# A gated graph layer whose start is re-staged: x before the adjacency, on both DMA queues, and its rows four to a partition

## The chip, the cores and the metric

The program runs on one core of a Trainium2 chip. The metric is the time of the whole execution on the device in microseconds. Three runs of the kernel before took 927.2 us in the median (927.05 to 929.86); the profiled execution took 927.5 us, of which 925.7 us is the span from the first to the last instruction.

## The reference

```python
# x: 8192 x 128, adj: 8192 x 8192, all float32
agg = adj @ x
msg = relu(agg @ W_msg.T + b_msg)
gi = msg @ W_ih.T + b_ih ; gh = x @ W_hh.T + b_hh     # three gates of 128 columns each
r = sigmoid(i_r + h_r) ; z = sigmoid(i_z + h_z) ; n = tanh(i_n + r * h_n)
out = layernorm(x + (1 - z) * n + z * x)              # over the 128 columns
```

The 256 MiB of `adj` are read once; the product `adj @ x` is nearly all of the arithmetic.

## The kernel before

**Tiles, chunks, pieces.** The 8192 output rows are 16 *tiles* of 512 rows. A tile's slab of `adj` (512 x 8192) comes in 4 *chunks* of 4 MB. A chunk is four DMAs of 1 MB, one per band of 32 partitions: bands 0 and 1 are issued by SP, bands 2 and 3 by ACT, so two DMA queues share it. Chunks go to two slots of `raw` in turn (chunk q to slot q % 2). A chunk is 4 *pieces*; a piece holds 512 contraction rows for all 512 output rows.

**One piece.** DVE turns it (L277, a transpose in 32 x 32 blocks) into one of four slots of `turned`. ACT rounds three of its four 128-row blocks to the reduced format (`high`, L418), POOL (and for odd pieces partly DVE, L284) subtracts to get the remainder `low` (L528). PE multiplies: the fourth block as full float32 with `x_whole` (L575, two instructions), the three others as `high` with `x_low` and `x_high` (L580, L581) and `low` with `x_high` (L591). Semaphores order all this; each engine's instructions stand in the order in which they are written.

**Slots set the loads.** The next load into a slot of `raw` is issued by SP and by ACT when the four pieces of the chunk in it have been turned (`next_chunk`).

**The recurrent part.** During tile t the gates of tile t-1 run between the pieces (`gru`). The tile's own 512 rows of x come again as `rows` (L218, 256 KB), PE transposes them as four 128 x 128 blocks to `ps_h` (L609). At its end PE transposes the four blocks of `mixed`, a part of the tensor `work`, to `ps_m` (L642); there the block is the stationary operand and the identity streams. DVE takes the mean and variance (L335, L340), POOL does four small steps on 128 x 4 numbers (L538 to L547: add eps, power -1/2, negate the mean, multiply), ACT normalises (L465), SP stores 256 KB (L222; L226 in quarters for the last tile).

**The start.** x must be split once into `x_high`, `x_low` and `x_whole`. It is loaded into the upper half of `raw` (`x_stage`), that is into slot 1, so chunk 1 of tile 0 can be loaded only when all of x is split. SP issues x in quarters of four DMAs of 256 KB (L196), and the order on SP is quarter 0, its half of chunk 0, quarters 1 to 3. ACT loads the weights into slot 3 of `turned`, then its half of chunk 0. ACT makes `x_high` and `x_whole` (L391, L392), DVE `x_low` (L260); quarter q is split behind piece q-1 on both engines.

Of the kernel before, what the change touches and what calls it, by code (L numbers as in the profile page):

```python
# [5 lines left out]
def gated_graph_layer(nc, x, adj, w_msg, b_msg, w_ih, w_hh, b_ih, b_hh, out):  # L6
# [45 lines left out]
    CHUNK_INC = 16 * QUADS  # L52
    EPS = 1e-5
# [8 lines left out]
    rows_v = x.rearrange("(t h p) d -> t p h d", h=QUADS, t=TILES)  # L62
    out_v = out.rearrange("(t h p) d -> t p h d", h=QUADS, t=TILES)
# [9 lines left out]
    with ctx:  # L73
# [33 lines left out]
        eps = sb("eps", [P, QUADS])  # L107
        waited = sb("waited", [P, 1])
        zero = sb("zero", [P, QUADS])
# [28 lines left out]
        w_in = sem("w_in")  # L138
        x_high_done = sem("x_high_done")
        x_low_done = sem("x_low_done")  # L140
# [51 lines left out]
        def _(sp):  # L192
            def load_x(q):
                blocks = slice(q * BLOCKS // QUARTERS, (q + 1) * BLOCKS // QUARTERS)
                for h in (0, 2, 1, 3):
                    sp.dma_start(x_stage[LANES * h:LANES * (h + 1), blocks, :],  # L196
                                 x_v[h, :, blocks, :]).then_inc(x_in[q], 16)

            def await_split(q):
                sp.wait_ge(x_high_done, 2 * q)  # L200
                sp.wait_ge(x_low_done, q)
# [53 lines left out]
        def _(ve):  # L255
            def split_x(q):

                ve.wait_ge(x_high_done, 2 * q + 1)
                ts = slice(q * TILES // QUARTERS, (q + 1) * TILES // QUARTERS)
                nc.vector.tensor_tensor(x_low[:, ts, :], x_split[:, ts, 0:SPLIT * D], x_high[:, ts, :].bitcast(fp32),  # L260
                                        ALU.subtract).then_inc(x_low_done, 1)

            def turn(t, s, first):
                q, k = divmod(s, PIECES_CHUNK)
                if k == 0:
                    ve.wait_ge(raw_in[q % RAW], CHUNK_INC * (CHUNKS // RAW * t + q // RAW + 1))
                if first and s == RING - 1:
                    ve.wait_ge(w_turned, 1)
# [33 lines left out]
            def gru(u, s):  # L302
# [39 lines left out]
            nc.vector.memset(zero[:, :], 0.0).then_inc(consts_done, 1)  # L342
            nc.vector.memset(eps[:, :], 4 * EPS).then_inc(consts_done, 1)
            nc.vector.memset(minus_half[:, :], -0.5).then_inc(consts_done, 1)
            split_x(0)

            ve.wait_ge(w_done, 2)
            nc.vector.tensor_tensor(half_bias[:, 0:2], bias[:, B_IR:B_IR + 2], bias[:, B_HR:B_HR + 2],
                                    ALU.add).then_inc(bias_done, 1)
            nc.vector.tensor_copy(half_bias[:, 2:3], bias[:, B_HN:B_HN + 1]).then_inc(bias_done, 1)  # L350
            ve.wait_ge(w_high_done, 2)
            nc.vector.tensor_tensor(w_low[:, 0:3, :], ps_h[:, D:4 * D].rearrange("p (k d) -> p k d", d=D),
                                    w_high[:, 0:3, :].bitcast(fp32), ALU.subtract).then_inc(w_low_done, 1)
            nc.vector.tensor_tensor(w_low[:, 3:6, :], ps_m[:, 0:3 * D].rearrange("p (k d) -> p k d", d=D),
                                    w_high[:, 3:6, :].bitcast(fp32), ALU.subtract).then_inc(w_low_done, 1)
            ve.wait_ge(bias_done, 2)
            nc.vector.tensor_scalar(half_bias[:, :], half_bias[:, :], 0.5, None,
                                    ALU.mult).then_inc(bias_done, 1)
# [20 lines left out]
        def _(act):  # L379
            act.dma_start(w_rows[:, 0, :], w_msg).then_inc(w_in, 16)  # L380
            act.dma_start(w_rows[:, 1:4, :], w_ih.rearrange("(k e) d -> e k d", e=P)).then_inc(w_in, 16)
            act.dma_start(w_rows[:, 4:7, :], w_hh.rearrange("(k e) d -> e k d", e=P)).then_inc(w_in, 16)
            act.dma_start(bias_rows[0:1, :], b_msg.rearrange("(k e) -> k e", k=1)).then_inc(w_in, 16)
            act.dma_start(bias_rows[1:4, :], b_ih.rearrange("(k e) -> k e", e=P)).then_inc(w_in, 16)
            act.dma_start(bias_rows[4:7, :], b_hh.rearrange("(k e) -> k e", e=P)).then_inc(w_in, 16)

            def split_x(q):

                act.wait_ge(x_in[q], 16 * QUADS)
                ts = slice(q * TILES // QUARTERS, (q + 1) * TILES // QUARTERS)  # L390
# [301 lines left out]
```

## Time and profile before

| | before |
|---|---|
| median of 3 runs | 927.2 us |
| profiled execution | 927.5 us |
| its span | 925.7 us |
| mean granted TensorE clock | 0.979 of full speed |
| busy share of the span | PE 94%, POOL 84%, DVE 81%, ACT 61% |
| moved by DMA | 281.59 MB, mean 304 GB/s |

The profile is one execution. Busy time is the time in which an engine had an instruction; matmuls overlap each other, so a row's duration is longer than the step from one start to the next. Rows of the timeline give the start in us from the start of the span, the duration in us, and in brackets the idle time of the engine before the row and what ended it.

### The profile page before, as it was taken

The numbers are of one execution on the slowest core, as the hardware profiler recorded it, in microseconds if no ns is written. First come the engines' busy times: TensorE is split into PE (matmuls) and PEld (weight loads), VectorE is DVE, ScalarE is ACT, GpSimd is POOL, SyncE is SP. The second block draws the span as 40 slices with busy tenths as digits, with TensorE's granted clock in tenths as the row PEclk, the third lists the DMA queues.
The fourth block names the chain that finished last, engine by engine and source line by source line (L and its number), as shares of the span: only waits on it lengthen the run. The fifth ranks groups of instructions, "written<-read, shape, count | busy, mean of one in ns | idle before, by whom it ended". The sixth has DMA issues, their size and how long they took to land.

```text
span 925.7 us, 11834 instructions
## 1 busy us (share of the span) xinstructions
PE 865.9 (94%) x3272; PEld 608.9 (66%) x3272; DVE 753.4 (81%) x668; ACT 563.2 (61%) x589; POOL 777.0 (84%) x326
## 2 busy tenths in 40 slices
PE   0549999999999999999999999999999999999994
PEld 0326666677767777777777777777777767777772
DVE  1546878898978979888997979888998888899782
ACT  1424666666666666666766666667666666666662
POOL 0328889989998998989898998999899888989891
PEclk9859999999999999999999999999999999999997
DMA  9699999999999999999999999999999999999920
GB/s 269 114 284 313 334 304 307 331 342 350 295 318 347 314 342 314 338 303 330 323 350 344 318 302 323 330 317 350 348 306 349 276 348 311 335 323 329 340 76 22
DMA packets 161526, 281.59 MB, mean 304 GB/s; under 512 B 4967, under 2 KB 30446, under 8 KB 161518
## 3 DMA queue, kind: packets, MB, share of 16 engines
q1 hardware_dynamic: 92976, 146.81, 52.2%
q10 hardware_dynamic: 68542, 134.69, 45.1%
q8 instruction: 3, 0.05, 0.0%
q14 instruction: 5, 0.04, 0.0%
HBM read 277.29 MB, written 4.19 MB: 304 GB/s over the span
## 4 chain that ended last, share of the span: by engine, by line
PE 76%; DMA 13%; DVE 4%; ACT 2%; POOL 2%; issue 1%; SPq 1%; ACTq 0%; POOLq 0%; DVEq 0%
DMA raw<-in_adj 11%; PE ps_a L575 10%; PE ps_a L580 9%; PE ps_a L581 9%; PE ps_b L575 9%; PE ps_a L591 9%; PE ps_b L591 7%; PE ps_b L580 7%; PE ps_b L581 7%; DVE turned L277 2%; DMA raw<-in_x 2%; POOL low L528 2%; ACT high L418 1%; PE ps_m L630 1%; DVE x_low L260 1%
## 5 line engine op out<-in xcount | busy, mean ns | idle before, releaser
L528 POOL TENSOR_TENSOR low<-turned,high 128x1536 fp32r<-128x1536 f32 (+1 forms) x256 | 751.9, 2959 | 125.6 <-ACT high L418 69.7
L277 DVE STREAM_TRANSPOSE turned<-raw 128x2048 f32<-128x2048 f32 x256 | 580.0, 2290 | 127.3 <-DMA raw<-in_adj 112.8
L418 ACT ACTIVATE high<-turned 128x1536 fp32r<-128x1536 f32 x256 | 381.5, 1490 | 322.1 <-POOL low L528 153.1
L580 PE MATMUL ps_a<-high,x_low 128*128 128x512 f32 x384 | 203.8, 531 | 1.7 <-ACT high L418 1.6
L580 PE MATMUL ps_b<-high,x_low 128*128 128x512 f32 x384 | 201.5, 525 | 1.0 <-ACT high L418 1.0
L575 PE MATMUL ps_a<-turned,x_whole 128*128 128x512 f32 x256 | 134.8, 608 | 27.5 <-DVE turned L277 27.5
L581 PE MATMUL ps_a<-high,x_high 128*128 128x512 f32 x384 | 153.8, 401 | 0.0
L581 PE MATMUL ps_b<-high,x_high 128*128 128x512 f32 x384 | 151.1, 393 | 0.0
L575 PE MATMUL ps_b<-turned,x_whole 128*128 128x512 f32 x256 | 130.8, 592 | 1.3 <-DVE turned L277 1.3
L591 PE MATMUL ps_a<-low,x_high 128*128 128x512 f32 x384 | 110.2, 395 | 5.5 <-DVE low L284 5.5
L591 PE MATMUL ps_b<-low,x_high 128*128 128x512 f32 x384 | 109.1, 392 | 0.1
L580 PEld LDWEIGHTS ps_a<-high,x_low 128*128 128x128 f32 x384 | 73.7, 192 | 50.9 <-issue 26.7
L580 PEld LDWEIGHTS ps_b<-high,x_low 128*128 128x128 f32 x384 | 72.1, 188 | 45.6 <-issue 28.3
L581 PEld LDWEIGHTS ps_a<-high,x_high 128*128 128x128 f32 x384 | 74.1, 193 | 40.6 <-issue 28.6
L581 PEld LDWEIGHTS ps_b<-high,x_high 128*128 128x128 f32 x384 | 72.3, 188 | 40.7 <-issue 29.5
L591 PEld LDWEIGHTS ps_a<-low,x_high 128*128 128x128 f32 x384 | 72.9, 190 | 22.4 <-issue 6.1
L284 DVE TENSOR_TENSOR low<-turned,ps_high 128x512 fp32r<-128x512 f32 x128 | 83.4, 652 | 3.7 <-PE ps_b L591 3.1
L591 PEld LDWEIGHTS ps_b<-low,x_high 128*128 128x128 f32 x384 | 72.0, 188 | 16.6 <-POOL low L528 0.5
L425 ACT ACTIVATE ps_high<-high 128x512 f32<-128x512 f32 x128 | 77.3, 604 | 4.1
L575 PEld LDWEIGHTS ps_a<-turned,x_whole 128*128 128x128 f32 x256 | 49.0, 193 | 45.8 <-issue 26.9
L575 PEld LDWEIGHTS ps_b<-turned,x_whole 128*128 128x128 f32 x256 | 45.6, 189 | 10.2 <-issue 2.1
L465 ACT ACTIVATE work<-ps_m,shift,rstd 128x128 f32<-128x128 f32 x64 | 23.9, 453 | 6.0 <-POOL shift L547 6.0
(93 smaller groups left out, 473.5 us busy)
## 6 DMA issues: line engine op xcount, KB each, us to landing
raw<-in_adj SPq DMA_DIRECT2D x128, 1024.0 KB, 12.7
raw<-in_adj ACTq DMA_DIRECT2D x128, 1024.0 KB, 13.6
raw<-in_x SPq DMA_DIRECT2D x16, 256.0 KB, 7.3
rows<-in_x SPq DMA_DIRECT2D x16, 256.0 KB, 11.5
out<-work SPq DMA_DIRECT2D x15, 256.0 KB, 10.5
out<-work SPq DMA_DIRECT2D x4, 64.0 KB, 1.6
turned<-in_L_gnn_W_ih ACTq DMA_DIRECT2D x1, 192.0 KB
turned<-in_L_gnn_W_hh ACTq DMA_DIRECT2D x1, 192.0 KB
```

The source lines that it names most:

```text
L260: nc.vector.tensor_tensor(x_low[:, ts, :], x_split[:, ts, 0:SPLIT * D], x_high[:, ts, :].bitcast(fp32), ALU.subtract).then_inc(x_low_done, 1)
L277: nc.vector.transpose(dst, src).then_inc(piece_turned, 1)
L284: nc.vector.tensor_tensor(low[:, s % HALVES, (SPLIT - 1) * ROWS:], turned[:, s % RING, SPLIT - 1, :], ps_high[:, :], ALU.subtract).then_in ...
L418: nc.scalar.activation(high[:, s % HALVES, :], turned[:, s % RING, 0:SPLIT, :].rearrange("p b r -> p (b r)"), ACT.Copy).then_inc(high_done, 1)
L425: nc.scalar.activation(ps_high[:, :], high[:, s % HALVES, (SPLIT - 1) * ROWS:].bitcast(fp32), ACT.Copy).then_inc(high_copied, 1)
L465: nc.scalar.activation(y[:, h, :], ps_m[:, h * D:(h + 1) * D], ACT.Identity, bias=shift[:, h:h + 1], scale=rstd[:, h:h + 1]).then_inc(norm ...
L528: nc.gpsimd.tensor_tensor(low[:, s % HALVES, 0:n], turned[:, s % RING, :, :].rearrange("p b r -> p (b r)")[:, 0:n], high[:, s % HALVES, 0: ...
L575: nc.tensor.matmul(ps[:, :], x_whole[:, s, :], turned[:, s % RING, SPLIT, :], start=(s % (PIECES // 2) == 0), stop=False)
L580: nc.tensor.matmul(ps[:, :], x_low[:, s, b * D:(b + 1) * D], rhs, start=False, stop=False)
L581: last = nc.tensor.matmul(ps[:, :], x_high[:, s, b * D:(b + 1) * D], rhs, start=False, stop=False)
L591: last = nc.tensor.matmul(ps[:, :], x_high[:, s, b * D:(b + 1) * D], low[:, s % HALVES, b * ROWS:(b + 1) * ROWS], start=False, stop=stop a ...
L630: nc.tensor.matmul(ps_m[:, :], w_msg_t[:, :], agg, start=True, stop=True).then_inc(msg_mm, 1)
```

## The change

- All 16 DMAs of x are issued ahead of any of `adj`: SP issues bands 0 and 1 of each quarter, ACT bands 2 and 3. The weights move from ACT's queue to SP's, between quarters 1 and 2.
- Chunk 0 of tile 0 comes in two halves of columns (`load_half`, eight DMAs of 512 KB, runs of 1,024 bytes instead of 2,048), each with its own semaphore; pieces 0 and 1 wait for the first, 2 and 3 for the second.
- The split of x leaves ACT. DVE makes `x_high` and `x_whole` of all quarters and `x_low` of quarters 1 and 3 before its first piece; POOL makes `x_low` of quarters 0 and 2. SP issues its half of chunk 1 when the split is done; ACT does so behind the first piece's rounding.
- PE runs ten float32 matmuls on the weights (result unused) behind the weights' transposes; DVE turns piece 3 only after them, since the weights lie in its slot. The weights' preparation on DVE moves behind piece 2.
- Two of the four small norm steps (add eps, negate the mean) move from POOL to DVE.
- Each partition of `rows` and of the output now holds four consecutive rows of x (`(t p h)` instead of `(t h p)`): the load of `rows` and the store run over 2,048 contiguous bytes per partition instead of four times 512. To match, L609 writes its block to every fourth column of `ps_h`, and L642 reads every fourth column of `mixed` (a step of 16 bytes in both).

```diff
-    rows_v = x.rearrange("(t h p) d -> t p h d", h=QUADS, t=TILES)
-    out_v = out.rearrange("(t h p) d -> t p h d", h=QUADS, t=TILES)
+    rows_v = x.rearrange("(t p h) d -> t p h d", h=QUADS, t=TILES)
+    out_v = out.rearrange("(t p h) d -> t p h d", h=QUADS, t=TILES)
...
             load_x(0)
-            load_chunk(0, 0)
-            for q in range(1, QUARTERS):
-                load_x(q)
-            await_split(QUARTERS)
+            load_x(1)
+            sp.dma_start(w_rows[:, 0, :], w_msg).then_inc(w_in, 16)
...
+            load_x(2)
+            load_x(3)
+            load_half(0)
+            load_half(1)
+            await_split()
             load_chunk(0, 1)
...
             def split_x(q):
-                ve.wait_ge(x_high_done, 2 * q + 1)
...
+                ve.wait_ge(x_in[q], 16 * QUADS)
+                nc.vector.tensor_copy(x_high[:, x_tiles(q), :],
+                                      x_split[:, x_tiles(q), 0:SPLIT * D]).then_inc(x_high_done, 1)
+                nc.vector.tensor_copy(x_whole[:, x_tiles(q), :],
+                                      x_split[:, x_tiles(q), SPLIT * D:]).then_inc(x_whole_done, 1)
+                if low_by_vector(q):
...
-            split_x(0)
+            for q in range(QUARTERS):
+                split_x(q)
             for s in range(PIECES):
                 turn(0, s, True)
                 lows(0, s, True)
-                if s < QUARTERS - 1:
-                    split_x(s + 1)
+                if s == 2:
+                    prepare_weights()
...
+                    ve.wait_ge(moments_done, QUADS * (u + 1))
+                    nc.vector.tensor_scalar(var_eps[:, :], moments[:, :, 1], 4 * EPS, None,
+                                            ALU.add).then_inc(var_done, 1)
+                    nc.vector.tensor_scalar(minus_mean[:, :], moments[:, :, 0], -1.0, None,
+                                            ALU.mult).then_inc(mean_done, 1)
...
+                if s == 0:
+                    await_split()
+                    load_chunk(0, 1)
...
-                        last = nc.tensor.transpose(ps_h[:, h * P:(h + 1) * P], rows[:, h, :], ident[:, :])
+                        cols = ps_h[:, :].rearrange("d (p h) -> d h p", h=QUADS)[:, h, :]
+                        last = nc.tensor.transpose(cols, rows[:, h, :], ident[:, :])
...
-                        cols = slice(h * P, (h + 1) * P)
-                        last = nc.tensor.transpose(ps_m[:, cols], mixed[:, cols], ident[:, :])
+                        cols = mixed.rearrange("d (p h) -> d h p", h=QUADS)[:, h, :]
+                        last = nc.tensor.transpose(ps_m[:, h * P:(h + 1) * P], cols, ident[:, :])
...
+            for _k in range(WARM_UP):
+                last = nc.tensor.matmul(ps_z[:, :], ident[:, :],
+                                        w_rows[:, 0:PER, :].rearrange("p k d -> p (k d)"), start=True, stop=True)
+            last.then_inc(warmed, 1)
```

What SP issues first, before (`raw<-in_x` is x, `raw<-in_adj` a part of a chunk, `rows` tile 0's rows):

```order
L196 DMA raw<-in_x 32x16x128 x4
L206 DMA raw<-in_adj 32x16x512 x2
L196 DMA raw<-in_x 32x16x128 x12
L206 DMA raw<-in_adj 32x16x512 x2
L218 DMA rows<-in_x 128x4x128
```

And what SP issues first in the changed kernel (`turned<-in_L_gnn_...` are the weights and biases):

```order
L213 DMA raw<-in_x 32x16x128 x4
L255 DMA turned<-in_L_gnn_W_msg 128x128
L256 DMA turned<-in_L_gnn_W_ih 128x3x128
L257 DMA turned<-in_L_gnn_W_hh 128x3x128
L258 DMA turned<-in_L_gnn_b_msg 1x128
L259 DMA turned<-in_L_gnn_b_ih 3x128
L260 DMA turned<-in_L_gnn_b_hh 3x128
L213 DMA raw<-in_x 32x16x128 x4
L219 DMA raw<-in_adj 32x16x256 x4
L231 DMA raw<-in_adj 32x16x512 x2
L243 DMA rows<-in_x 128x512
```

SP's sixteen x DMAs have become eight (the other eight are the first that ACT issues), none stands behind a part of `adj` any more, and the last two `raw<-in_adj` of each list are chunk 1.

DVE at the start, before (behind the three memsets; `x_low` is the split, `turned<-raw` a piece, `half_bias` and `w_low` the weights' preparation):

```order
L260 TENSOR_TENSOR x_low<-raw,x_high 128x1536
L348 TENSOR_TENSOR half_bias<-bias 128x2
L350 COPY half_bias<-bias 128x1
L352 TENSOR_TENSOR w_low<-ps_h,w_high 128x384
L354 TENSOR_TENSOR w_low<-ps_m,w_high 128x384
L357 TENSOR_SCALAR half_bias<-half_bias 128x3
L277 STREAM_TRANSPOSE turned<-raw 128x16x4x32
L260 TENSOR_TENSOR x_low<-raw,x_high 128x1536
L277 STREAM_TRANSPOSE turned<-raw 128x16x4x32
```

DVE in the changed kernel, from quarter 1's split to piece 2 (`x_high` and `x_whole` are now made here):

```order
L292 CAST x_high<-raw 128x1536
L294 COPY x_whole<-raw 128x512
L298 TENSOR_TENSOR x_low<-raw,x_high 128x1536
L292 CAST x_high<-raw 128x1536
L294 COPY x_whole<-raw 128x512
L292 CAST x_high<-raw 128x1536
L294 COPY x_whole<-raw 128x512
L298 TENSOR_TENSOR x_low<-raw,x_high 128x1536
L319 STREAM_TRANSPOSE turned<-raw 128x16x4x32 x3
```

The split stands in one block ahead of the pieces, no longer between them, and the first three pieces stand together.

## Rows read from the trace of the kernel before

**Rows 1.** The page: the engines over the span, and the granted clock of PE in 40 slices.
```profile
PE 865.9 (94%) x3272; PEld 608.9 (66%) x3272; DVE 753.4 (81%) x668; ACT 563.2 (61%) x589; POOL 777.0 (84%) x326
PEclk9859999999999999999999999999999999999997
```

**Rows 2.** Timeline of PE: the first product of tiles 0, 1, 2, 3 and 15.
```profile
24.67 2.04 PE L575 MATMUL ps_a<-turned,x_whole 128*128 128x512 f32 x2 [12.89 <-DVE turned L277]
...
107.82 1.02 PE L575 MATMUL ps_a<-turned,x_whole 128*128 128x512 f32 x2
...
162.19 1.02 PE L575 MATMUL ps_a<-turned,x_whole 128*128 128x512 f32 x2
...
215.73 1.02 PE L575 MATMUL ps_a<-turned,x_whole 128*128 128x512 f32 x2
...
852.21 1.02 PE L575 MATMUL ps_a<-turned,x_whole 128*128 128x512 f32 x2
```

**Rows 3.** Two stretches: busy us per engine (instructions), granted clock, DMA share, GB/s.
```profile
110.00:163.00 53.00, 52.23 (x199) 36.02 (x198) 43.86 (x40) 32.70 (x36) 46.72 (x20) 1.00 1.02 310
322.00:375.00 53.00, 53.00 (x206) 37.67 (x206) 46.62 (x42) 34.59 (x36) 48.61 (x21) 1.00 1.02 332
```

**Rows 4.** Waits of DVE and of SP's queue: us in total, times, longest.
```profile
DVE turned L277 <- DMA raw<-in_adj: 112.8, 45, 11.8
...
SPq L201 <- DVE x_low L260: 17.8, 1, 17.8
```

**Rows 5.** Timeline of DVE: the first piece of chunks 1 to 6.
```profile
62.54 4.50 DVE L277 STREAM_TRANSPOSE turned<-raw 128x2048 f32<-128x2048 f32 x2 [11.75 <-DMA raw<-in_adj]
...
77.84 4.50 DVE L277 STREAM_TRANSPOSE turned<-raw 128x2048 f32<-128x2048 f32 x2 [5.24 <-DMA raw<-in_adj]
...
91.53 4.51 DVE L277 STREAM_TRANSPOSE turned<-raw 128x2048 f32<-128x2048 f32 x2 [3.63 <-DMA raw<-in_adj]
...
104.06 4.50 DVE L277 STREAM_TRANSPOSE turned<-raw 128x2048 f32<-128x2048 f32 x2 [1.86 <-DMA raw<-in_adj]
...
118.30 4.50 DVE L277 STREAM_TRANSPOSE turned<-raw 128x2048 f32<-128x2048 f32 x2 [3.58 <-POOL low L528]
...
131.81 4.51 DVE L277 STREAM_TRANSPOSE turned<-raw 128x2048 f32<-128x2048 f32 x2 [2.85 <-DMA raw<-in_adj]
```

**Rows 6.** Four stretches of the start, columns as in rows 3.
```profile
4.00:7.00 3.00, 0.00 (x0) 0.00 (x0) 0.00 (x0) 1.28 (x1) 0.00 (x0) 1.00 1.21 231
10.00:19.00 9.00, 1.78 (x8) 1.36 (x8) 2.99 (x6) 2.54 (x6) 0.00 (x0) 1.00 1.06 346
24.00:34.00 10.00, 5.05 (x9) 2.90 (x10) 5.78 (x3) 3.96 (x4) 3.46 (x1) 0.95 1.22 222
37.00:47.00 10.00, 4.88 (x14) 2.44 (x12) 6.99 (x3) 3.95 (x5) 3.95 (x2) 0.82 0.00 0
```

**Rows 7.** Split of x: the last `x_low`, and ACT's `x_high` by line (us, mean ns).
```profile
44.25 3.75 DVE L260 TENSOR_TENSOR x_low<-raw,x_high 128x1536 fp32r<-128x1536 f32 x1 [2.93 <-ACT x_high L391]
...
L391 ACT ACTIVATE x_high<-raw 128x1536 fp32r<-128x1536 f32 x4 | 5.9, 1478 | 4.4 <-DMA raw<-in_x 4.4
```

**Rows 8.** DMA issues of x: the page's line (count, KB, us to landing), SP's timeline.
```profile
raw<-in_x SPq DMA_DIRECT2D x16, 256.0 KB, 7.3
...
4.11 26.09 SPq L196 DMA_DIRECT2D raw<-in_x  x12
```

**Rows 9.** Timeline of PE: the recurrent part's transposes in tile 7.
```profile
411.18 0.60 PE L609 MATMUL ps_h<-ident,rows 128*128 128x128 f32 x4
411.62 1.02 PE L575 MATMUL ps_b<-turned,x_whole 128*128 128x512 f32 x2
...
414.55 0.60 PE L642 MATMUL ps_m<-ident,work 128*128 128x128 f32 x4
```

**Rows 10.** Timeline: one of POOL's norm steps at the end; a small DVE step.
```profile
921.29 0.20 POOL L544 TENSOR_TENSOR minus_mean<-zero,moments 128x4 f32<-128x4 f32 x1
...
14.04 0.16 DVE L357 TENSOR_SCALAR half_bias<-half_bias 128x3 f32<-128x3 f32 x1
```

More of the change, by code:

```diff
@@ L52, in gated_graph_layer @@
     CHUNK_INC = 16 * QUADS
+    HALF = COLS // 2
+    WARM_UP = 10
     EPS = 1e-5
@@ L138, in gated_graph_layer @@
         w_in = sem("w_in")
+        x_whole_done = sem("x_whole_done")
         x_high_done = sem("x_high_done")
-        x_low_done = sem("x_low_done")
+        x_low_done_ve = sem("x_low_done_ve")
+        x_low_done_pool = sem("x_low_done_pool")
+        half_in = [sem(f"half_in{k}") for k in range(HALVES)]
+        warmed = sem("warmed")
         piece_turned = sem("piece_turned")
@@ L193, in load_x, with load_half, await_split @@
             def load_x(q):
[L194 to L201, printed above, removed]
+                for h in SP_BANDS:
+                    sp.dma_start(x_stage[LANES * h:LANES * (h + 1), x_blocks(q), :],
+                                 x_v[h, :, x_blocks(q), :]).then_inc(x_in[q], 16)
+            def load_half(k):
+                cols = slice(k * HALF, (k + 1) * HALF)
+                for h in SP_BANDS:
+                    sp.dma_start(raw[LANES * h:LANES * (h + 1), 0, :, cols],
+                                 adj_v[h, 0, :, :, cols]).then_inc(half_in[k], 16)
+            def await_split():
+                sp.wait_ge(x_whole_done, QUARTERS)
+                sp.wait_ge(x_high_done, QUARTERS)
+                sp.wait_ge(x_low_done_ve, QUARTERS // 2)
+                sp.wait_ge(x_low_done_pool, QUARTERS // 2)
             def load_chunk(t, q):
@@ L345, in _ @@
-            split_x(0)
[L347 to L353, printed above, removed]
@@ L359, in _ @@
+            nc.vector.memset(eps[:, :], 0.0)
+            nc.vector.memset(minus_half[:, :], -0.5).then_inc(consts_done, 1)
+            for q in range(QUARTERS):
+                split_x(q)
             for s in range(PIECES):
@@ L379, in _, with load_x, load_half, await_split @@
         def _(act):
[L380 to L390, printed above, removed]
-                nc.scalar.activation(x_high[:, ts, :], x_split[:, ts, 0:SPLIT * D], ACT.Copy).then_inc(x_high_done, 1)
-                nc.scalar.activation(x_whole[:, ts, :], x_split[:, ts, SPLIT * D:], ACT.Copy).then_inc(x_high_done, 1)
+            def load_x(q):
+                for h in ACT_BANDS:
+                    act.dma_start(x_stage[LANES * h:LANES * (h + 1), x_blocks(q), :],
+                                  x_v[h, :, x_blocks(q), :]).then_inc(x_in[q], 16)
+            def load_half(k):
+                cols = slice(k * HALF, (k + 1) * HALF)
+                for h in ACT_BANDS:
+                    act.dma_start(raw[LANES * h:LANES * (h + 1), 0, :, cols],
+                                  adj_v[h, 0, :, :, cols]).then_inc(half_in[k], 16)
+            def await_split():
+                act.wait_ge(x_whole_done, QUARTERS)
+                act.wait_ge(x_high_done, QUARTERS)
+                act.wait_ge(x_low_done_ve, QUARTERS // 2)
+                act.wait_ge(x_low_done_pool, QUARTERS // 2)
             def load_chunk(t, q):
@@ L473, in copy_a @@
                     nc.scalar.activation(sum_a[:, :], ps_a[:, :], ACT.Copy).then_inc(a_copied, 1)
-            load_chunk(0, 0)
-            split_x(0)
+            for q in range(QUARTERS):
+                load_x(q)
+            load_half(0)
+            load_half(1)
             act.wait_ge(w_turned, 1)
@@ L531, in subtract_low, with split_low @@
                                         ALU.subtract).then_inc(low_done, 1)
+            def split_low(q):
+                pool.wait_ge(x_high_done, q + 1)
+                nc.gpsimd.tensor_tensor(x_low[:, x_tiles(q), :], x_split[:, x_tiles(q), 0:SPLIT * D],
+                                        x_high[:, x_tiles(q), :].bitcast(fp32),
+                                        ALU.subtract).then_inc(x_low_done_pool, 1)
             def gru(u, s):
                 if s == 13:
-                    pool.wait_ge(moments_done, QUADS * (u + 1))
-                    if not isinstance(u, int) or u:
-                        pool.wait_ge(normed, QUADS * u)
-                    nc.gpsimd.tensor_tensor(var_eps[:, :], moments[:, :, 1], eps[:, :],
-                                            ALU.add).then_inc(var_done, 1)
                     pool.wait_ge(var_done, u + 1)
@@ L548, in gru @@
                                             ALU.mult).then_inc(shift_done, 1)
-            pool.wait_ge(consts_done, 3)
+            for q in range(QUARTERS):
+                if not low_by_vector(q):
+                    split_low(q)
+            pool.wait_ge(consts_done, 1)
             for s in range(PIECES):
```

71 lines of the change are left out of this document (45 added, 26 removed).

## Prediction

> **What bounds the kernel now.** I read the page's busy shares first, then the timeline of PE for the first product of each tile, then two stretches, then the waits, and last the DMA rates of the start. PE is busy 94% of the span [rows 1]. Its tiles begin at 107.82, 162.19, 215.73 and so on to 852.21 us [rows 2]: from tile 3 to tile 15 that is 636.48 us, 53.04 us a tile, and in a stretch of it PE is busy 53.00 of 53 us at the full clock [rows 3]. So from tile 3 on PE sets the pace, and what is done on DVE, ACT and POOL there is covered as long as PE doesn't wait.
>
> The start is another matter. Tile 0 begins at 24.67 and tile 1 only at 107.82 [rows 2], 83.2 us for a tile that has no gates to compute; 30 us and more over a steady tile. Tiles 1 and 2 take 54.37 and 53.54 us, 1.8 us over the steady pace together. In these stretches DVE waits for `adj`: most of a total of 112.8 us in 45 waits [rows 4] has no cost later, but the first piece of chunk 1 comes only at 62.54 after 11.75 us of waiting [rows 5]. The cause is the split. Quarters 1 to 3 of x stand behind chunk 0 on one queue, where they move at 222 GB/s with PE and DVE mostly idle [rows 6]; the last is split at 44.25 + 3.75 = 48.0 us [rows 7], SP waits 17.8 us for that [rows 4], and from 37 to 47 us the DMA engines move nothing [rows 6]. Then chunks come as fast as DMA and slots allow: the first pieces of chunks 1 to 6 stand 15.30, 13.69, 12.53, 14.24 and 13.51 us apart [rows 5], against 53.04/4 = 13.26 us that PE wants. Nothing of the lost 30 us is ever regained. The chunk's arrival in tile 0 is therefore worth its full time at the end, and that is what I add up.
>
> **The start, step by step.** DMA begins to move at about 2 us (an estimate, from SP's x issues that follow each other up to 4.11 us [rows 8]).
> - x and weights. x is 16 x 256 KB = 4.19 MB [rows 8], the weights 0.46 MB by their shapes. With both queues on runs of 512 bytes the rate was 231 GB/s, with one 222 [rows 6]; I take 231: 4.65/0.231 = 20.1 us, all there at 22.1.
> - Chunk 0, 4.19 MB in runs of 1,024 bytes, a size no row shows. Bounds: 231 GB/s as for 512 bytes (18.1 us) and 346 as for 2,048 on both queues (12.1 us) [rows 6]. I take 14.5 us, between them: first half at 29.4, second at 36.6. The kernel before began its products at 24.67, so here tile 0 starts later, at some 32 us.
> - The split must keep up, or chunk 1 is not issued. No row shows these copies on DVE; ACT took 1.48 us for `x_high` [rows 7], so I price DVE's two copies at 2 us a quarter, between 1 and 4 (below for a copy that runs faster than ACT's, above when POOL works beside it, as the 3.75 us of `x_low` [rows 7] against a quiet DVE). The last quarter needs two copies and an `x_low`: 22.1 + 2 + 3.75 = about 28 us. Chunk 0 is still moving then until 36.6, so SP queues its half of chunk 1 with 8 us to spare. ACT issues its half behind the first piece's rounding, at about 29.4 + 2.3 + 1.5 = 33 us, 3 us to spare. Cover gone, a later split would cost its delay one for one. POOL's two `x_low` end before DVE's last.
> - ACT is held by its 12 issues at the start, as SP was for 26.09 us by its own 12 [rows 8]; ACT's next work is the weights' rounding, wanted by DVE behind piece 2 at about 39 us. No cost.
> - Chunk 1 follows without a gap at 346 GB/s: 36.6 + 12.1 = 48.7 us, against 62.54.
> - Chunk 2 needs piece 3 of chunk 0 turned. DVE turns piece 2 at 36.6, then prepares the weights (about 1.5 us, moved here), then piece 3, done at about 43 us: chunk 2 is queued 5 us before chunk 1 has landed. Three more chunks at 13.5 us, the mean of the last four distances in rows 5 (the 15.30 belongs to two chunks issued at once): chunk 4's first piece at 48.7 + 40.5 = 89.2 us, against 104.06. **Gain 14.9 us.**
> - Warm-up: ten float32 matmuls of two instructions, each pair 1.02 us at the full clock and 2.04 at half [rows 2], 10 to 20 us from some 17 us on, when the weights have landed and been transposed. At the worst end they end at 37, ahead of piece 3 (which waits for them) and 5 us after piece 0 could be multiplied; chunk 1 is 12 us away then, so nothing on the path. The granted clock of PE fell to 0.8 and 0.5 in the second and third slices [rows 1], the lower of the levels 1.2 and 2.4 GHz for part of them, yet tile 1 started 3.8 us after its chunk's first piece [rows 2, 5], so a slow clock in tile 0 had no price that reached tile 1. I give the warmer clock nothing.
>
> **The loop and the end.** `rows` and the stores become runs of 2,048 bytes: 0.26 MB each at 346 instead of 222 GB/s [rows 6], 0.42 us of DMA time saved twice a tile. Only where DMA is behind does it count; half of the 1.8 us that tiles 1 and 2 lose, 0.9 us. POOL loses two steps of 0.20 us, DVE gets two of 0.16 [rows 10]; DVE has 6 of 53 us free in the loop [rows 3], so nothing (without that cover 0.32 x 15 = 5 us). In the last tile the chain goes through these steps: the negation, 921.29 to the next step 0.28 us later [rows 10], runs beside the power. Gain 0.3 us.
>
> The transposes are the unknown. Four take PE from 411.18 to 411.62, 0.44 us [rows 9]; `L609` will write, `L642` will load as stationary operand, every fourth number. 15 tiles on the path have four of each: 30 x 0.44 = 13.2 us in all. No row has such a stride on PE. Bounds: nothing lost (less than nothing is excluded, the work being the same) to four times the step, as if the three numbers passed over cost as much as the one taken, 39.6 us more. I take nothing: the nearest row is the transpose itself.
>
> The Trainium skill speaks against it (Advanced Engine Details and Errata, Memory Cachelines): SBUF wants two hits on a 16-byte line, and any access pattern in PSUM that isn't contiguous slows matmuls significantly. No run here shows that yet. By the rule, if it means double, the sum would be 924; by the row, 911.
>
> **Sum**, against the profiled 927.5 us: 14.9 + 0.9 + 0.3 = 16.1, so 911.4; that execution stands 0.3 us above the median 927.2, so I forecast **911 us**. Its own range is 905 to 917: chunk 0's two rates give 2.4 us less or 3.6 more, the chunk distance and the split the rest.
>
> **Rivals.**
> 1. *Strided transposes slow PE.* PE has no slack in the loop [rows 3], so each 0.44 us step that grows counts 30 times. Doubled: +13.2, 924 us; four times: +39.6, 951 us. It decides from 2.2 times on, where the 16.1 us are used up. For it: the stride is in both, on the bounding engine. Against: half of each transpose (the load or the write) stays as it is, and the slower of the two may hide the other. Chance 0.16; of it 0.04 still faster, 0.03 the same, 0.09 slower.
> 2. *Two queues add up.* If x moved at 2 x 222 = 444 GB/s, it would be there 9.6 us sooner, and the start would gain 24.5 us; with tile 0's own work then in the way about 901 us. For: in rows 6 the one-queue stretch may have been bounded by its queue. Against: 231 with both [rows 6]. Chance 0.08.
> 3. *DMA sets the pace to the end.* If every chunk from the fourth on came 13.5 us after the one ahead, the last (59 distances on) would start at 885.7; before, it was at about 852.21 + 39.8 - 3.8 = 888.2. Gain 2.5: 925 us, no change. For: rows 5's distances are over PE's 13.26. Against: tiles 3 to 14 ran at 53.04 us with 332 GB/s and PE full [rows 2, 3]. Chance 0.06; 0.01 faster, 0.03 the same, 0.02 slower.
>
> **Chances.** The forecast has 0.70. Within 0.3% (2.8 us) is what a measurement here can't tell from no change. Faster: 0.70 + 0.08 + 0.04 + 0.01 = 0.83; same 0.06; slower 0.11. The range reaches to the second rival below and towards the doubled transposes above: 901 to 920.
>
> **What would show it.** Right: no idle DMA from 3 us on; x all there at 22, the first piece at 29 to 32, chunk 1's at 46 to 53, chunk 4's at 86 to 93, tile 1's first product some 15 us earlier and tiles of 53 us from then on. L609 and L642 still 0.44 us from the first to the product behind. Wrong: a gap in DMA before chunk 1 (the split is late); tiles of 54 us with PE full (transposes); tiles of 54 us with DVE waiting for `adj` (the third rival). If chunk 4 is early and tile 1 isn't, PE was behind, and tile 0 is bounded by something that I took for covered.

## The result, and the profile after

The changed kernel takes 918.53 us (median of 8 runs, 917.03 to 921.55) where the kernel before, on the same chip, takes 924.85 (8 runs, 923.66 to 929.86): a ratio of 0.9937, with a 95% interval of 0.9923 to 0.9951. It is faster, and inside the range of 901 to 920, though outside the 905 to 917 that the prediction gave its own sum; and the change is 6.3 us and not 16. The profiled executions are 927.5 and 917.8 us, with spans of 925.7 and 915.7; that of before lies in the upper part of its runs, so the traces differ by 10.0 us and the medians by less. The page after: the lines that answer to [rows 1], and the chain that ended last, by engine; behind them the chain of the kernel before.

```profile
PE 871.9 (95%) x3292; PEld 609.0 (67%) x3292; DVE 780.9 (85%) x705; ACT 552.3 (60%) x581; POOL 778.7 (85%) x296
PEclk9999999999999999999999999999999999999997
...
PE 59%; DVE 14%; POOL 12%; issue 6%; DMA 5%; SPq 2%; ACT 1%; DVEq 1%; POOLq 0%; ACTq 0%
```

```profile
PE 76%; DMA 13%; DVE 4%; ACT 2%; POOL 2%; issue 1%; SPq 1%; ACTq 0%; POOLq 0%; DVEq 0%
```

DVE is busy 27.5 us more than before, most of it in one step that is named below. POOL has not become lighter: it gave away two steps a tile, 6.5 us in all, and took over two `x_low` at the start, 7.1 us. DVE and POOL now hold 26% of the chain that ended last, where they held 6%. The timeline of PE for the first products of tiles 0, 1, 3 and 15, against [rows 2]:

```profile
31.54 1.19 PE L631 MATMUL ps_a<-turned,x_whole 128*128 128x512 f32 x1 [3.66 <-DVE turned L319]
...
91.91 0.70 PE L631 MATMUL ps_a<-turned,x_whole 128*128 128x512 f32 x1
...
200.64 0.59 PE L631 MATMUL ps_a<-turned,x_whole 128*128 128x512 f32 x1
...
843.36 1.02 PE L631 MATMUL ps_a<-turned,x_whole 128*128 128x512 f32 x2
```

The 10.0 us of the spans come apart here. Tile 1 begins 107.82 - 91.91 = 15.9 us earlier. From tile 1 to tile 15 it takes 751.45 us where it took 744.39: 7.1 us are given back, most of them spread over the loop (from tile 3 to tile 15 53.56 us a tile for 53.04). Behind tile 15's start 72.3 us are left for 73.5: 1.2 us gained. 15.9 - 7.1 + 1.2 = 10.0. The question for the experiments is the 7.1.

The start did what was forecast. DVE's timeline for the first pieces of chunks 0, 1, 2 and 4, against [rows 5]; then four stretches, columns as in [rows 3]:

```profile
29.08 4.50 DVE L319 STREAM_TRANSPOSE turned<-raw 128x2048 f32<-128x2048 f32 x2 [3.06 <-DMA raw<-in_adj]
...
50.86 4.50 DVE L319 STREAM_TRANSPOSE turned<-raw 128x2048 f32<-128x2048 f32 x2 [5.74 <-DMA raw<-in_adj]
...
63.30 4.51 DVE L319 STREAM_TRANSPOSE turned<-raw 128x2048 f32<-128x2048 f32 x2 [2.38 <-DMA raw<-in_adj]
...
89.54 4.50 DVE L319 STREAM_TRANSPOSE turned<-raw 128x2048 f32<-128x2048 f32 x2 [4.03 <-DMA raw<-in_adj]
```

```profile
10.00:19.00 9.00, 3.97 (x11) 2.61 (x12) 3.88 (x5) 1.61 (x2) 1.77 (x1) 1.00 1.20 280
22.50:27.50 5.00, 5.00 (x13) 2.09 (x11) 2.96 (x3) 0.00 (x0) 0.16 (x1) 1.00 1.10 347
31.00:37.00 6.00, 5.46 (x13) 3.41 (x14) 5.07 (x4) 3.70 (x4) 3.94 (x2) 0.72 1.10 210
...
322.00:375.00 53.00, 52.65 (x204) 37.36 (x203) 47.51 (x43) 33.51 (x36) 47.71 (x18) 1.00 0.97 322
```

The forecast was 29.4 us for chunk 0, 48.7 for chunk 1 and 89.2 for chunk 4. Runs of 1,024 bytes move at 347 GB/s, the upper bound of [rows 6] and not the middle that I took; from 31 to 37 us, though, only 210 GB/s move, and the two nearly cancel. In the loop (the last row) PE is busy 52.65 of 53 us where it was 53.00: it now waits. PE's largest new wait in the loop (us in total, times, longest), and then DVE's groups by line (us, mean ns), show for what:

```profile
PE ps_b L647 <- DVE low L326: 4.6, 13, 0.4
```

```profile
L384 DVE TENSOR_SCALAR var_eps<-moments 128x4 f32<-128x4 f32 x16 | 25.7, 1608 | 0.5
...
L386 DVE TENSOR_SCALAR minus_mean<-moments 128x4 f32<-128x4 f32 x16 | 2.5, 158 | 0.0
...
L380 DVE COPY waited<-eps 128x1 f32<-128x1 f32 x16 | 2.5, 154 | 0.5
```

Two operations alike, 128x4 with a constant, take 1,608 and 158 ns. The timeline of tile 8 tells them apart:

```profile
508.33 5.86 POOL L577 TENSOR_TENSOR low<-turned,high 128x1536 fp32r<-128x1536 f32 x2 [0.45 <-PE ps_b L647]
...
511.82 0.15 DVE L380 COPY waited<-eps 128x1 f32<-128x1 f32 x1
...
512.29 1.93 DVE L384 TENSOR_SCALAR var_eps<-moments 128x4 f32<-128x4 f32 x1
...
514.13 0.16 DVE L386 TENSOR_SCALAR minus_mean<-moments 128x4 f32<-128x4 f32 x1
514.20 2.30 DVE L319 STREAM_TRANSPOSE turned<-raw 128x2048 f32<-128x2048 f32 x1
...
516.38 0.40 PE L637 MATMUL ps_b<-high,x_high 128*128 128x512 f32 x1
516.43 0.65 DVE L326 TENSOR_TENSOR low<-turned,ps_high 128x512 fp32r<-128x512 f32 x1
...
517.13 0.53 PEld L647 LDWEIGHTS ps_b<-low,x_high 128*128 128x128 f32 x3 [0.79 <-DVE low L326]
517.13 0.98 PE L647 MATMUL ps_b<-low,x_high 128*128 128x512 f32 x3 [0.35 <-DVE low L326]
...
517.95 0.40 PE L654 MATMUL ps_r<-state_high,w_low 128*128 128x512 f32 x1
```

POOL's low part ends at 508.33 + 5.86 = 514.19; the step of `L384`, begun at 512.29, ends at 514.22, as if it had been held until POOL let go. It is so in all 15 tiles of the loop: the step ends 0.02 to 0.03 us behind one of POOL's low operations. In tile 14 it happened to begin only 0.3 us ahead of that end; there it took 0.31 us, and the tile 52.98. `L386` begins as POOL's operation ends and takes 0.16. The copy of one column, begun while POOL worked, took 0.15. Behind the long step, the turn of a piece and then DVE's remainder `L326` come late, and PE waits for that remainder: `L647` begins 0.75 us behind the product ahead of it, where it is 0.23 at the piece before (513.44 and 513.67), and its three products and their weight loads take 0.82 us to the next product for 0.70 there. Together that is 0.64 us, nearly all that tile 8 has grown by (53.59 us for 52.92).

### The profile page after: what moved, and what is told of

Read it like the earlier page. It is cut to its first block, busy times and chain, and to the rows that moved or that the text cites. A ratio compares the mean times of both kernels' runs of the same rounds, so it can differ in the third digit from the quotient of the medians.

```text
span 915.7 us, 11883 instructions
## 1 busy us (share of the span) xinstructions
PE 871.9 (95%) x3292; PEld 609.0 (67%) x3292; DVE 780.9 (85%) x705; ACT 552.3 (60%) x581; POOL 778.7 (85%) x296
## 4 chain that ended last, share of the span: by engine, by line
PE 59%; DVE 14%; POOL 12%; issue 6%; DMA 5%; SPq 2%; ACT 1%; DVEq 1%; POOLq 0%; ACTq 0%
POOL low L577 12%; PE ps_a L631 11%; PE ps_a L637 9%; PE ps_a L636 9%; DVE turned L319 9%; PE ps_a L647 8%; DMA raw<-in_adj 5%; PE ps_b L647 5%; PE ps_b L631 3%; PE ps_b L636 2%; PE ps_b L637 2%; DVE low L326 2%; PE ps_m L687 2%; DVE stats L377 1%; SPq L213 1%
## 5 line engine op out<-in xcount | busy, mean ns | idle before, releaser
L636 PE MATMUL ps_a<-high,x_low 128*128 128x512 f32 x384 | 201.2, 524 | 0.9 <-ACT high L469 0.9
L636 PE MATMUL ps_b<-high,x_low 128*128 128x512 f32 x384 | 198.5, 517 | 0.1
L637 PE MATMUL ps_a<-high,x_high 128*128 128x512 f32 x384 | 151.5, 394 | 0.0
L631 PE MATMUL ps_a<-turned,x_whole 128*128 128x512 f32 x256 | 132.6, 600 | 6.3 <-DVE turned L319 6.3
L647 PE MATMUL ps_b<-low,x_high 128*128 128x512 f32 x384 | 110.6, 396 | 4.6 <-DVE low L326 4.6
L647 PE MATMUL ps_a<-low,x_high 128*128 128x512 f32 x384 | 109.7, 394 | 4.5 <-DVE low L326 4.5
L636 PEld LDWEIGHTS ps_a<-high,x_low 128*128 128x128 f32 x384 | 72.6, 189 | 47.8 <-issue 25.2
L637 PEld LDWEIGHTS ps_b<-high,x_high 128*128 128x128 f32 x384 | 72.3, 188 | 38.2 <-issue 27.1
L647 PEld LDWEIGHTS ps_b<-low,x_high 128*128 128x128 f32 x384 | 71.1, 188 | 25.5 <-DVE low L326 10.2
L647 PEld LDWEIGHTS ps_a<-low,x_high 128*128 128x128 f32 x384 | 72.4, 189 | 21.1 <-issue 4.9
L326 DVE TENSOR_TENSOR low<-turned,ps_high 128x512 fp32r<-128x512 f32 x128 | 82.9, 648 | 2.3 <-PE ps_b L647 2.3
L591 POOL TENSOR_TENSOR rstd<-var_eps,minus_half 128x4 f32<-128x4 f32 x16 | 16.1, 1009 | 15.9 <-DVE var_eps L384 14.5
## 6 DMA issues: line engine op xcount, KB each, us to landing
raw<-in_adj SPq DMA_DIRECT2D x4, 512.0 KB, 14.9
```

The lines of the kernel that those rows point to most:

```text
L326: nc.vector.tensor_tensor(low[:, s % HALVES, (SPLIT - 1) * ROWS:], turned[:, s % RING, SPLIT - 1, :], ps_high[:, :], ALU.subtract).then_in ...
L591: nc.gpsimd.tensor_tensor(rstd[:, :], var_eps[:, :], minus_half[:, :], ALU.pow).then_inc(rstd_done, 1)
L631: nc.tensor.matmul(ps[:, :], x_whole[:, s, :], turned[:, s % RING, SPLIT, :], start=(s % (PIECES // 2) == 0), stop=False)
L636: nc.tensor.matmul(ps[:, :], x_low[:, s, b * D:(b + 1) * D], rhs, start=False, stop=False)
L637: last = nc.tensor.matmul(ps[:, :], x_high[:, s, b * D:(b + 1) * D], rhs, start=False, stop=False)
L647: last = nc.tensor.matmul(ps[:, :], x_high[:, s, b * D:(b + 1) * D], low[:, s % HALVES, b * ROWS:(b + 1) * ROWS], start=False, stop=stop a ...
```

## The experiments

Each ratio is to the kernel before, run beside the experiment on the same chip: its median was 924.98 us for the first four experiments, 924.60 for the next four and 924.28 for the last two. The diffs leave out semaphore waits and increments; `...` stands for code that is not shown.

**The norm steps back on POOL**, and nothing else undone:

```diff
-nc.vector.tensor_scalar(var_eps[:, :], moments[:, :, 1], 4 * EPS, None, ALU.add)
-nc.vector.tensor_scalar(minus_mean[:, :], moments[:, :, 0], -1.0, None, ALU.mult)
...
+nc.gpsimd.tensor_tensor(var_eps[:, :], moments[:, :, 1], eps[:, :], ALU.add)
...
+nc.gpsimd.tensor_tensor(minus_mean[:, :], zero[:, :], moments[:, :, 0], ALU.subtract)
```

> The changed kernel with all four small norm steps back on POOL; all else as changed. Theory A (one DVE step that waits for POOL): in the trace of the changed kernel the eps step on DVE takes 1.6 us in the mean, ends 0.02 us behind a POOL subtraction each time, and holds up the remainder of piece 13, for which PE waits; tiles 2 to 13 take 53.6 us, and 52.98 in the one tile where the step happened to meet no POOL subtraction. So tiles of 52.9 us again, 13 x 0.65 = 8.5 us less than the changed kernel: about 910 us, 0.984 of before. Theory B (the transposes with a stride of four slow PE): no change against the changed kernel, 918 us, 0.994 of before. Theory C (DMA sets the pace): as B.

915.18 us (910.58 to 918.23), ratio 0.9899 (0.9870 to 0.9929). In its trace (span 910.2) most tiles take 52.9 to 53.0 us again, as theory A has it; a few take 53.5 to 54.1, and DVE waits for `adj` 108.7 us in all, where it is 100.5 with single columns (the third experiment). Its runs are spread over 7.7 us; the fastest fits A, the median lies between. Moving the steps away gains, but not all that I expected.

**The layout and the transposes as before**, the norm on DVE:

```diff
-rows_v = x.rearrange("(t p h) d -> t p h d", h=QUADS, t=TILES)
+rows_v = x.rearrange("(t h p) d -> t p h d", h=QUADS, t=TILES)
...
-cols = ps_h[:, :].rearrange("d (p h) -> d h p", h=QUADS)[:, h, :]
-last = nc.tensor.transpose(cols, rows[:, h, :], ident[:, :])
+last = nc.tensor.transpose(ps_h[:, h * P:(h + 1) * P], rows[:, h, :], ident[:, :])
```

(and `out_v` and `L699` alike)

> The changed kernel with the rows and the output laid out as before (512-byte runs, contiguous transposes); the norm steps stay on DVE. Theory A: the transposes cost at most the 0.03 us a tile that the step behind L699 has grown by, so 918 us within 1.5 us, tiles of 53.6 us. Theory B: tiles of 52.9 us, about 910 us, 0.984 of before. Theory C: slower than the changed kernel, as 0.8 us more DMA time a tile are needed.

920.16 us (917.68 to 921.05), ratio 0.9946 (0.9925 to 0.9967); tiles of 53.6 us as in the changed kernel. The strided transposes are not where the 7.1 us went.

**Single columns**: each of the two steps as four steps of 128x1.

```diff
-nc.vector.tensor_scalar(var_eps[:, :], moments[:, :, 1], 4 * EPS, None, ALU.add)
+for h in range(QUADS):
+    nc.vector.tensor_scalar(var_eps[:, h:h + 1], moments[:, h, 1:2], 4 * EPS, None, ALU.add)
```

(`minus_mean` alike)

> The changed kernel with the two DVE norm steps written as four and four steps of one column (128x1) each. Theory A, narrower: the 128x4 step runs in a form that needs what POOL holds during a subtraction, and a 128x1 step does not, as the 128x1 copy beside it takes 0.15 us with POOL busy or not. Then eight steps of 0.15 us or less each, in all about 0.6 us of DVE for the 1.8 us now, tiles of 52.9 to 53.1 us, 910 to 913 us, 0.984 to 0.987 of before. Theory A, wider (any such step waits for POOL): the first of the eight takes 1.6 us and the time stays at 918 us or grows by 0.5 us a tile. Theory B: 918 us or more.

909.66 us (908.60 to 911.72), ratio 0.9844 (0.9821 to 0.9867). DVE's groups of this kernel by line, and the stretch that stands above for the changed kernel:

```profile
L385 DVE TENSOR_SCALAR var_eps<-moments 128x1 f32<-128x1 f32 x64 | 5.4, 147 | 0.5
L388 DVE TENSOR_SCALAR minus_mean<-moments 128x1 f32<-128x1 f32 x64 | 5.2, 144 | 0.0
```

```profile
322.00:375.00 53.00, 53.00 (x206) 37.74 (x205) 48.23 (x51) 34.43 (x36) 48.17 (x19) 1.00 1.00 327
```

Eight steps of 0.15 us take the place of two, beside a POOL that works as before, and PE is full again; its wait for `L326` at this place is down to one of 0.4 us. 116 of the 128 steps lie wholly inside one of POOL's low operations, and none takes more than 0.155 us. The same work on the same engine at the same place gains 8.9 us: it was neither DVE's load nor the place, but what an operation of four columns waits for. This version beats both kernels.

**The kernel before, with only the two steps moved to DVE** (the edit is the first one's, the other way round):

> The kernel before with nothing but the two norm steps moved to DVE. Theory A: tiles of 53.6 us from tile 2 on, so 13 x 0.65 = 8.5 us slower, less the few tenths that its DMA waits hide already (tiles of 53.64 with a DMA wait exist before as well): 930 to 933 us, 1.006 to 1.009 of before. Theories B and C: no change, 924.5 us, within 0.2%.

933.93 us (931.48 to 934.45), ratio 1.0094 (1.0073 to 1.0115): by itself this part of the change costs 9.0 us. The step there, by line:

```profile
L342 DVE TENSOR_SCALAR var_eps<-moments 128x4 f32<-128x4 f32 x16 | 25.6, 1601 | 0.5
```

The next six stand on the kernel with single columns. **Mixing weights prepared behind the split**, when POOL has nothing to do:

```diff
+            prepare_weights()
             for s in range(PIECES):
...
-                if s == 2:
-                    prepare_weights()
```

> The kernel with single columns (909.66 us), and the mixing weights are prepared on DVE right behind the split of x, while POOL has nothing to do, instead of behind piece 2. Theory A (an operation of DVE on more than one column, or with two inputs, that starts beside a running operation of POOL ends with it): the comparison of 2 columns and the scaling of 2 columns, 2.2 and 2.5 us beside POOL's low part, take 0.16 us each, as in the kernel before the change; piece 3 is turned some 4 us earlier (about 38.4 us for 42.3) and chunk 2 is asked for at about 41 us for 44.6. The time falls by 0 to 4 us: by 4 if chunk 2's own issue sets the arrival of chunk 4, by 0 if the queues are full until then, which the chunks 12 to 14 us apart at some 350 GB/s speak for; 908.5 us is expected. Rival: the two operations are slow in themselves in this place; then they take 2 us there too, and the first piece is turned 4 us later.

909.78 us (908.57 to 911.77), ratio 0.9837 (0.9818 to 0.9855). DVE's timeline of the changed kernel, with POOL's row, and then of this one:

```profile
33.06 9.25 POOL L577 TENSOR_TENSOR low<-turned,high 128x1536 fp32r<-128x1536 f32 x3 [10.40 <-ACT high L469]
...
36.76 2.16 DVE L391 TENSOR_TENSOR half_bias<-bias 128x2 f32<-128x2 f32 x1
...
39.83 2.51 DVE L400 TENSOR_SCALAR half_bias<-half_bias 128x3 f32<-128x3 f32 x1
42.26 2.30 DVE L319 STREAM_TRANSPOSE turned<-raw 128x2048 f32<-128x2048 f32 x1
```

```profile
25.80 0.16 DVE L393 TENSOR_TENSOR half_bias<-bias 128x2 f32<-128x2 f32 x1
...
26.86 0.16 DVE L402 TENSOR_SCALAR half_bias<-half_bias 128x3 f32<-128x3 f32 x1
```

2.16 and 2.51 us become 0.16 and 0.16. In the changed kernel the scaling ends at 42.34 us, 0.03 behind POOL's last operation of the row: the same holding, and it meets an operation with two inputs too. SP asks for chunk 2 at 39.24 us and not at 44.77, but the chunk comes at 62.25 instead of 63.03 and chunk 4 at 88.12 instead of 88.54: the DMA engines were full from 39 to 62 us (DMA share 1.04, 320 GB/s), and the time is the same.

**Plain layout**, as in the second experiment:

> The kernel with single columns (909.66 us), and rows and output are laid out as before the change: runs of 512 bytes, transposes that write and read 128 columns side by side. Theory A with a small worth of the layout, from the run that undid it beside the slow norm (920.16 for 918.53 us): x comes about 1 to 2 us later, chunk 4 with it, and the time is 911 us (910 to 912.5). Rival (transposes at a distance of 4 columns cost PE time in every tile): 16 tiles by 0.1 us and more, and the plain layout is faster, 908 us or less.

909.99 us (907.36 to 910.63), ratio 0.9833 (0.9814 to 0.9853). Neither the 1.3 us that theory A wanted nor the rival's gain: with the norm mended, the layout is worth nothing that these runs can tell.

**No warm-up of PE** (the loop of `L710` left out, whose products nothing uses; piece 3 then waits for the weights' transposes alone):

> The kernel with single columns (909.66 us) without the matmuls that keep PE at work until the split is done. Theory A: tile 0's steps wait for chunks of the matrix (6 to 14 us apart), so PE's clock in the first 5 to 10 us is covered by those waits: 0 to +1 us, the first product of tile 1 within 0.5 us of 91.5 us. Rival: the warm-up is worth what the clock loses, at half the clock twice the time of the first products, and nothing behind takes it back: +2 to +4 us.

910.86 us (908.36 to 914.67), ratio 0.9854 (0.9829 to 0.9878). Its first product of tile 0 is at 31.38 and that of tile 1 at 92.62 us, 1.1 later than with it; but the kernel with the early weights, which has the warm-up, begins tile 1 at 92.48 too. The median is 1.2 us up, inside the spread. The rival's 2 to 4 us are not there; whether the warm-up is worth one is open.

**Chunk 0 whole** in place of halves (`load_half(0)`, `load_half(1)` become `load_chunk(0, 0)` on both queues, and the pieces' waits follow):

> The kernel with single columns (909.66 us), and chunk 0 is loaded whole on the two queues in place of halves. Theory A: chunk 0's first piece comes at some 34 us instead of 29.1 (1 MB and then another on the same queues at 350 GB/s, 3 us each, and the half's own 2 to 3 us), but chunk 4's arrival is set by the sum of the bytes, and tile 1's first product stays within 1 us of 91.5: 0 to +1 us in the time. Rival: each chunk waits for a buffer that the pieces of the one before give free, so a chunk 0 that is turned 4 us later sets every chunk behind it 4 us later: +3 to +5 us, and tile 1's first product at 95 us.

917.85 us (917.06 to 919.93), ratio 0.9925 (0.9909 to 0.9941): 8.2 us lost, more than either theory had. The first piece comes at 37.76 us and not at 29.00, tile 1 begins at 101.42 and not at 91.52. The DMA queues from 18 to 24 us (packets, MB, share), first of the changed kernel, where ACT's queue (q10) had gone on to the halves and SP's (q1) still had x to bring, then of this one:

```profile
q10 hardware_dynamic: 1142, 1.12, 64.8%
q1 hardware_dynamic: 1147, 0.76, 47.4%
```

```profile
q10 hardware_dynamic: 659, 1.27, 82.3%
q1 hardware_dynamic: 660, 0.33, 29.3%
```

Each queue gets as many packets, and a packet is one run here, so the queue with the longer runs gets the more bytes. Part of the 0.76 MB is already chunk 0, so the price for x shows better from 18 to 21 us, when SP's queue still carries x in both kernels: it moves 0.30 MB beside runs of 1,024 bytes and 0.17 beside runs of 2,048, about 100 and 57 GB/s. The split ends 4.3 us later (SP asks for chunk 1 at 30.42 instead of 26.09). The Trainium skill (DMA: Bandwidth & Descriptors, Queues, rings and completion order) has each DMA engine go round the queues that it has work for, one packet of several descriptors at a time. These rows agree in that the counts are equal; how many runs one turn takes they don't show.

**Chunk 0 whole, and ACT asks for chunk 1 before the first piece** and not behind its conversion, to price the other part of the 8.2 us:

```diff
+            await_split()
+            load_chunk(0, 1)
             for s in range(PIECES):
...
-                if s == 0:
-                    await_split()
-                    load_chunk(0, 1)
```

> The kernel with chunk 0 whole (917.85 us, 8.2 us over that with halves), and ACT asks for its half of chunk 1 as soon as x is split (about 30.5 us for 40.25). Theory A (two causes: x's last quarters on SP's queue move at 55 GB/s beside runs of 2,048 bytes on ACT's, at 102 to 151 beside runs of 1,024, as if each queue got as many packets, which makes the split 4.3 us later; and ACT's request behind the first piece leaves its queue idle from 30 to 46 us): the split stays at 30.4 us, the idle stretch of ACT's queue goes, chunk 1's first piece comes some 8 us earlier (51 us for 59.4), and of the 8.2 us some 4 come back: 913 to 914 us. Rival (the whole chunk's first piece at 37.8 us, 8.8 us later than the half's, sets everything behind it): 917 to 918 us, tile 1's first product at 101 us as without the edit.

913.13 us (911.84 to 916.34), ratio 0.9881 (0.9858 to 0.9904): 4.7 us come back, and tile 1 begins at 95.20. So the late request is worth somewhat over half. The other 3.5 us fit the later split (SP asks for chunk 1 at 29.57 us here), but the first piece is late too, at 36.99; no run took away either by itself, so that part is argued and not shown.

**The same edit with halves:**

> The kernel with single columns (909.66 us), and ACT asks for its half of chunk 1 as soon as x is split (about 26.2 us), as SP does, and not behind its conversion of the first piece (31.49 us). In the kernel with single columns ACT's queue moves nothing from 30 to 37 us while SP's alone moves 207 to 213 GB/s. Theory A (the late request sets that gap): ACT's queue moves through, 6 us at some 170 GB/s are 1 MB, at 350 GB/s 3 us: chunk 1's first piece comes 4 to 6 us earlier (45 to 46 us for 50.4), tile 1's first product 2 to 3 us earlier (89 us), 907 us. Rival 1 (a bound of bytes from the first request on): chunk 4 and tile 1 come when they did, within 0.5 us, 909.7 us. Rival 2 (the gap comes of SP's own chunk ahead of it, whenever ACT asks): ACT's queue still moves nothing for some 6 us, and the time is the same.

909.76 us (905.10 to 911.08), ratio 0.9828 (0.9803 to 0.9853). Chunk 1 comes 2.5 us earlier (47.93 for 50.42), tile 1 begins at 90.63 (0.9 earlier), and the median is the same, with runs spread over 6 us. Theory A's 907 us is not met; of the rivals neither fits as it was put. The slow stretch did not go, it moved. Queues of the changed kernel from 30 to 37 us, and of this one from 42 to 48:

```profile
q1 hardware_dynamic: 1057, 1.48, 110.0%
```

```profile
q1 hardware_dynamic: 672, 1.31, 106.9%
q10 hardware_dynamic: 2, 0.00, 0.4%
```

## Why the prediction was right in sign and wrong in size

**The failed step** is "POOL loses two steps of 0.20 us, DVE gets two of 0.16 [rows 10]; DVE has 6 of 53 us free in the loop [rows 3], so nothing". The duration came from `L357`, which ran at 14.04 us, at a time when POOL had nothing to do. Beside POOL's low part the step of four columns takes 1.61 us in the mean, ends with POOL's operation, and makes DVE's next pieces late. The free 6 us are no cover, since they lie elsewhere: in tile 8 DVE goes from one operation to the next without a pause of 0.1 us from 505.95 to 517.67. The prediction's own price without the cover, 5 us, rests on the same 0.16 and is too low as well. The term is +9.0 us (the norm move alone, on the kernel before) or +8.9 (single columns against four). The sum with it in place, 911.4 + 9.0 = 920.4, is 2.6 us above the profiled 917.8; and with the step mended the kernel takes 909.66, against the 911 forecast. So the other terms held together within 2 us. Neither of the two signs that the prediction gave for slow tiles, a full PE and a DVE that waits for `adj`, covers what came: a PE that waits for DVE's remainder.

The sign was on the table. `L260` in [rows 7] took 3.75 us, 44.25 to 48.00. The prediction names POOL at work beside it as a reason for a longer copy, but only for the start; it does not put the question to the norm's steps, although POOL is busy 84% of the span [rows 1]. The first `L260`, with POOL idle, and POOL's operation beside the last, from the kernel before:

```profile
10.94 1.76 DVE L260 TENSOR_TENSOR x_low<-raw,x_high 128x1536 fp32r<-128x1536 f32 x1 [9.99 <-ACT x_high L391]
...
42.92 3.46 POOL L528 TENSOR_TENSOR low<-turned,high 128x1536 fp32r<-128x1536 f32 x1 [5.43 <-ACT high L418]
```

POOL ends at 46.38, and 1.62 us later `L260` does. The second and third `L260` also begin beside an operation of POOL (28.25 and 37.09 us), and also end 1.6 us behind it. So the kernel before held the same lesson three times. The Trainium skill states the rule (SBUF — State Buffer, Who interferes with whom): DVE and GpSimd share one pair of ports as an exclusive lock for a whole instruction, which a DVE operation takes in a 2-port mode, or with two SBUF inputs against a GpSimd read. The held steps with four columns, three columns and two inputs agree; so do the steps of one column, 0.15 us beside POOL, if one column can't be split over two ports. The traces show when the steps end and not the ports, so this last part is argued. I weighed a rule on transposes and not this one.

**The start** was right: 15.9 us at tile 1 for 14.9 (14.5 of it in the arrival of chunk 4), x split at 26 us for 28, two copies of a quarter 0.96 + 0.42 us for the 2 that I took. It was right in part by luck. x moved at 280 GB/s from 10 to 19 us where I took 231, and chunk 0 at 347 where I took some 290; the queue stretch of 210 GB/s, which I did not foresee, took that back; chunk 1 came 2.2 us late and chunk 4 on time. The weights' preparation, priced at 1.5 us, took 5.5 us (36.76 to 42.26) for the same reason as the norm, behind a cover that held. One reading there is loose and bears on no term: from 24 to 34 us [rows 6] PE was busy 5.05 and DVE 5.78 of 10 us, which is half and not "mostly idle".

**The halves** I treated as a detail of when tile 0 starts. They are worth 8.2 us, and my working lacked the reasons: an early first piece lets ACT ask for chunk 1 in time (4.7 us, shown), and short runs leave x its share of the queues (the rest, as argued above). My forecast came out right there because the halves were in the kernel that I priced.

**Rival 1, the strided transposes:** refuted. The timeline of PE, with the product behind each group, against [rows 9], of which the last row here gives the product that followed `L642` in the kernel before; then the weight loads by line, the last again from the kernel before:

```profile
451.07 0.60 PE L666 MATMUL ps_h<-ident,rows 128*128 128x128 f32 x4
451.51 1.02 PE L631 MATMUL ps_b<-turned,x_whole 128*128 128x512 f32 x2
...
454.45 0.63 PE L699 MATMUL ps_m<-ident,work 128*128 128x128 f32 x4
454.92 1.02 PE L631 MATMUL ps_b<-turned,x_whole 128*128 128x512 f32 x2
...
414.99 1.02 PE L575 MATMUL ps_b<-turned,x_whole 128*128 128x512 f32 x2
```

```profile
L699 PEld LDWEIGHTS ps_m<-ident,work 128*128 128x128 f32 x64 | 10.1, 204 | 5.0 <-DVE work L372 3.8
...
L666 PEld LDWEIGHTS ps_h<-ident,rows 128*128 128x128 f32 x64 | 7.9, 141 | 2.6 <-issue 0.6
...
L642 PEld LDWEIGHTS ps_m<-ident,work 128*128 128x128 f32 x64 | 8.1, 144 | 5.5 <-DVE work L330 3.5
```

Writing every fourth number of PSUM leaves four transposes at 0.44 us. Loading every fourth column from SBUF takes 204 ns where it took 144, and the four take 0.47 us for 0.44: 0.03 us a tile, 0.5 in all. The nearest row was the right price. The rule on PSUM that the prediction cites from the Trainium skill shows no cost here; the one on SBUF fits the longer load, which hardly reaches the time. **Rival 2** (444 GB/s): x came at 280 in the stretch from 10 to 19 us. **Rival 3** (tiles of 54 us for want of `adj`): the tiles did grow to 53.6, but they are 53.0 with single columns, where DMA moves 327 GB/s in the stretch shown for 322.

**The loop's other terms**, 0.9 us for the longer runs and 0.3 for the last tile: behind tile 1's start the kernel with single columns takes 907.8 - 91.52 = 816.3 us, the kernel before 817.9. That is 1.6 us for 1.2, but with the plain layout it is 813.3, so the reason that I gave for the 0.9 is not shown.

**Open:** why the kernel with the norm on POOL is 5.5 us slower than that with single columns, where most tiles of both take 53.0 us. The trace at hand is of one of its faster runs (911.98 us) and shows 2.4 us more than that with single columns, beside more waits for `adj`, whose cause it doesn't show; of its runs at 917 to 918 there is no trace.

## What to carry to other kernels

Take the price of a small operation from a row in which its neighbours work as they will at the new place, and look at when it ends: one that ends with another engine's operation every time, as here in 15 tiles, is most likely held by it, and its duration is not its own. An engine's free time in a tile is no cover by itself; ask which piece is next on it and who waits for that. Where two queues ran side by side here, the length of the runs on one set the rate of the other.

## What the runs showed of the hardware

- DVE's step of 128x4 took 0.17 us with POOL idle (in the last tile) and up to 2.15 beside POOL's operation; steps of 128x1 took 0.14 to 0.155 beside the same operation.
- A request on ACT's queue, made when that queue was nearly or wholly empty and SP's had 1 MB requests under way, began to move 4.7 to 6.3 us later, once in each of five kernels: asked at 31.57 and moving at 37.9 us in the changed kernel; 31.49 and 37.7 with single columns; 40.25 and 46.0 with chunk 0 whole; 29.58 and 35.8, and 43.15 and 47.8, where ACT asks early (chunk 0 whole, then halves). SP's queue moved 1.0 to 1.3 MB alone meanwhile, at 210 to 220 GB/s. What orders the two was not tried.
